# Causal attention in a four-sublayer kernel: scores of a pair of heads from 64 rows each

**Trace summary.** The page is one execution under the profiler, slowest core; times in us unless marked ns, Lnnn a source line. Parts: engine busy times, 40 slices in busy tenths (PEclk is TensorE's granted clock), DMA queues, the critical chain, the costliest instruction groups (busy, mean ns, idle before and its releaser), DMA issues. The chain is left out here.

```text
span 588.4 us, 7223 instructions; the slowest of 8 cores (576.0 to 588.4 us)
## 1 busy us (share of the span) xinstructions
PE 439.5 (75%) x2630; PEld 254.6 (43%) x2630; DVE 391.0 (66%) x653; ACT 243.4 (41%) x422; POOL 215.7 (37%) x205
## 2 busy tenths in 40 slices
PE   0095077799988797799423745779998899999977
PEld 0032033345455465434121223334686566666656
DVE  5886688923687786666969599540627965657643
ACT  4512242431044546646455792721113333443431
POOL 4685411500844375481643322020405732233300
PEclk9999579788865555578856777789998989999999
DMA  7980003000093000160075000039333100000001
GB/s 209 316 209 0 0 1 41 1 0 0 2 282 131 19 2 3 56 232 0 0 229 198 0 2 1 2 105 333 65 72 75 69 1 0 2 2 1 1 1 36
DMA packets 11943, 39.66 MB, mean 67 GB/s; under 512 B 4164, under 2 KB 6596, under 8 KB 10244
## 3 DMA queue, kind: packets, MB, share of 16 engines
q1 hardware_dynamic: 11620, 33.96, 19.4%
q10 hardware_dynamic: 288, 5.24, 2.6%
HBM read 35.33 MB, written 0.72 MB: 61 GB/s over the span
## 5 line engine op out<-in xcount | busy, mean ns | idle before, releaser
L568 PE MATMUL m_bank<-cin,big 128*128 128x512 f32 (+1 forms) x136 | 71.2, 680 | 54.6 <-ACT work L808 24.1
L568 PEld LDWEIGHTS m_bank<-cin,big 128*128 128x128 f32 (+1 forms) x136 | 27.9, 214 | 95.0 <-issue 60.1
L1874 POOL TENSOR_SCALAR work<-work,a_total 128x128 f32<-128x128 f32 (+1 forms) x64 | 35.9, 561 | 70.1 <-DVE a_total L1927 69.9
L1838 ACT ACTIVATE work<-a_bank,a_nmax 128x128 f32<-128x128 f32 (+1 forms) x64 | 33.8, 528 | 64.4 <-DVE a_nmax L1922 64.2
L1922 DVE TENSOR_REDUCE a_nmax<-a_bank 128x1 f32<-128x128 f32 (+1 forms) x64 | 31.0, 486 | 30.2 <-PE a_bank L1734 29.3
L1733 PE MATMUL a_bank<-a_keys,a_q 128*128 128x128 f32 (+3 forms) x128 | 48.1, 462 | 2.7 <-ACT work L1838 2.7
L220 DVE TENSOR_TENSOR_SCAN work<-dve_bank,work 128x512 f32<-128x512 f32 x32 | 37.8, 1208 | 8.2 <-POOL work L165 8.2
L220 DVE TENSOR_TENSOR_SCAN work<-dve_bank,edges,work 128x512 f32<-128x512 f32 x32 | 39.7, 1272 | 0.6
L1776 PE MATMUL a_bank<-a_q,big 128*128 128x256 f32 x128 | 33.9, 392 | 2.0 <-ACT a_q L1826 2.0
L1112 DVE TENSOR_TENSOR m_late<-m_late,dve_bank 128x512 f32<-128x512 f32 x32 | 21.6, 674 | 18.3 <-ACT m_late L874 18.3
L149 ACT ACTIVATE work<-work 128x512 f32<-128x512 f32 x16 | 10.0, 627 | 55.9 <-POOL work L176 55.9
(11 more groups left out here) (300 smaller groups left out, 1022.8 us busy)
## 6 DMA issues: line engine op xcount, KB each, us to landing
big<-in_w1T SPq DMA_DIRECT2D x1, 4096.0 KB, 21.1
work<-in_w2T SPq DMA_DIRECT2D x2, 2048.0 KB, 9.2
wq<-in_wq SPq DMA_DIRECT2D x1, 4096.0 KB, 19.8
big<-in_wo ACTq DMA_DIRECT2D x1, 4096.0 KB, 22.7
big<-in_winT SPq DMA_DIRECT2D x1, 2688.0 KB, 17.7
big<-in_winT SPq DMA_DIRECT2D x1, 2048.0 KB, 20.3
m_wout<-in_woutT SPq DMA_DIRECT2D x1, 2048.0 KB
m_y<-in_fT SPq DMA_DIRECT2D x4, 256.0 KB, 5.2
```

The lines of the kernel that those rows point to most:

```text
L568: mm = nc.tensor.matmul(out[0:width, :], win[:, i, first:first + width], cin[:, i, :], start=(i == 0), stop=(i == CT - 1))
L1838: nc.scalar.activation(probs[:, n % NP_, 0:w], bank[n % 3][:, 0:w], ACT.Exp, bias=nmax[:, n % 8:n % 8 + 1], accum_out=total[:, n % 8:n % 8 ...
L1874: nc.gpsimd.tensor_scalar(probs[:, n % NP_, 0:w], probs[:, n % NP_, 0:w], total[:, n % 8:n % 8 + 1], 1.0, ALU.mult, ALU.mult).then_inc(poo ...
```

**Old kernel.**

| | before |
|---|---|
| time, median of 3 | 587.55 us (587.33 to 591.7) |
| profiled execution, its own time | 590.22 us |
| its span on the slowest core (core 3) | 588.4 us |
| spans of the 8 cores | 576.0 to 588.4 us |
| mean granted TensorE clock, cores 0 to 3 / 4 to 7 | 0.825 / 0.846 of full |
| TensorE busy in the span | 439.5 us (75%) |
| VectorE busy | 391.0 us (66%) |
| ScalarE busy | 243.4 us (41%) |
| GpSimd busy | 215.7 us (37%) |
| first and last score matmul start | 447.5 and 555.3 us |

**Reference program.**

```python
x = x + L0_attn(L0_cond(x, f, f))
x = x + L0_ffn(L0_cond2(x, f, f))
x = x + L1_attn(L1_cond(x, f, f))
x = x + L1_ffn(L1_cond2(x, f, f))

def L1_attn(x, Wq, Wk, Wv, Wo):
    q = apply_rope(heads(x @ Wq), pos)             # 32 heads of 64
    k = apply_rope(heads(x @ Wk), pos)             # 8 heads, each used by 4 query heads
    v = heads(x @ Wv)
    scores = einsum('bhqd,bhkd->bhqk', q, repeat(k, 4)) / sqrt(64)
    scores = where(causal, scores, finfo.min)
    attn = softmax(scores, axis=-1)
    return merge(einsum('bhqk,bhkd->bhqd', attn, repeat(v, 4))) @ Wo
```

**Change tried.** The scores of steps n and n+1 are made together: two matmuls, one contracting partitions 0 to 63 and one 64 to 127, into two banks, and then the two mask matmuls. For that the order of the steps is (head pair, t, par) where it was (head pair, par, t), the keys are stored once per pair of key heads without zeros, and the four `pt` buffers hold two pairs of heads where three were used in rotation. A pair of steps now waits until the exponential of step n-2 is done; before, step n waited for that of step n-3. The memset of `keys` is gone, and one add writes the rotated keys where two did.

```diff
-        keys = sb("keys", [P, KVH, S])
+        keys = sb("keys", [P, KVH // 2, S])
         values = sb("values", [P, TT, C])
         work = k.work
-        pt = [work[:, 4 * i:4 * i + 4, :] for i in range(3)]
+        pt = [work[:, 4 * i:4 * i + 4, :] for i in range(3)] + [sb("turned", [P, TT, S])]
         probs = work[:, 12:12 + NP_, :]
...
         out_ps = bank[6:8]
+        def step(n):
+            return n // 8, n % 8 // 2, n % 2
         w_landed = sem("w_landed")
...
-            def scores(n):
-                u, t = n // TT, n % TT
-                i, par = u // 2, u % 2
-                kv = 2 * (i // 2) + par
+            def both_scores(n):
+                i, t, _ = step(n)
                 if n == 0:
                     pe.wait_ge(w_landed, W_LANDED)
-                    pe.wait_ge(pool_zero, 2)
-                    pe.wait_ge(dv_k, 8)
-                if t == 0 and par == 0:
+                    pe.wait_ge(pool_zero, 1)
+                    pe.wait_ge(dv_k, 4)
+                if t == 0:
                     pe.wait_ge(dv_rot, i + 1)
-                if n >= 3:
-                    pe.wait_ge(act_exp, n - 2)
+                if n >= 2:
+                    pe.wait_ge(act_exp, n - 1)
                 w = (t + 1) * P
-                nc.tensor.matmul(bank[n % 3][:, 0:w], q[:, i, t * P:(t + 1) * P], keys[:, kv, 0:w], start=True, stop=False)
-                nc.tensor.matmul(bank[n % 3][:, t * P:w], k.identb[:, :], causal[:, :], start=False, stop=True).then_inc(pe_s, 1)
+                for par in range(2):
+                    rows = slice(64 * par, 64 * par + 64)
+                    nc.tensor.matmul(bank[(n + par) % 3][:, 0:w], q[rows, i, t * P:(t + 1) * P], keys[rows, i // 2, 0:w], start=True, stop=False)
+                for par in range(2):
+                    nc.tensor.matmul(bank[(n + par) % 3][:, t * P:w], k.identb[:, :], causal[:, :], start=False, stop=True).then_inc(pe_s, 1)
             def turn(n):
-                t = n % TT
+                t = step(n)[1]
                 pe.wait_ge(pool_p, n + 1)
...
                         mm = nc.tensor.matmul(bank[5][64 * par:64 * par + 64, j * P:S], values[:, j, kv * HD:(kv + 1) * HD],
-                                              pt[(2 * i + par) % 3][:, j, j * P:S], start=(j == 0), stop=(j == TT - 1))
+                                              pt[(2 * i + par) % 4][:, j, j * P:S], start=(j == 0), stop=(j == TT - 1))
                 mm.then_inc(pe_o, 1)
...
             for n in range(NS + LAG + 2):
-                if n < NS:
-                    scores(n)
+                if n < NS and n % 2 == 0:
+                    both_scores(n)
                 if 0 <= n - LAG < NS:
...
         def _(pool):
-            nc.gpsimd.memset(keys[:, :, :], 0.0).then_inc(pool_zero, 1)
             nc.gpsimd.memset(zero[:, :], 0.0).then_inc(pool_zero, 1)
...
             v.wait_ge(w_landed, W_LANDED)
-            v.wait_ge(pool_zero, 2)
             link = Link(v, dv_norm, 5, 0)
...
                 if g == 0:
-                    for h in range(2):
-                        r = slice(64 * h, 64 * h + 64)
-                        nc.vector.tensor_tensor(keys[r, 2 * i + h, :], kraw[r, i, :], swapped[0][r, i, :], ALU.add).then_inc(dv_k, 1)
+                    nc.vector.tensor_tensor(keys[:, i, :], src, swapped[0][:, i, :], ALU.add).then_inc(dv_k, 1)
                 else:
...
-                u, t = n // TT, n % TT
+                i, t, par = step(n)
                 v.wait_ge(pe_t, n + 1)
-                if u >= 3 and t == 0:
-                    v.wait_ge(pe_o, (u - 3) // 2 + 1)
-                nc.vector.tensor_copy(pt[u % 3][:, 0:t + 1, t * P:(t + 1) * P],
+                if i >= 2 and n % 8 == 0:
+                    v.wait_ge(pe_o, i - 1)
+                nc.vector.tensor_copy(pt[(2 * i + par) % 4][:, 0:t + 1, t * P:(t + 1) * P],
                                       bank[3 + n % 2][:, 0:(t + 1) * P].rearrange("p (j e) -> p j e", e=P)).then_inc(dv_pt, 1)
```

More of the change, by code:

```diff
@@ L1829, in _ @@
             for n in range(NS):
-                w = (n % TT + 1) * P
+                w = (step(n)[1] + 1) * P
                 act.wait_ge(dv_max, n + 1)
```

**Predicted.** TensorE was taken to set the pace of the 64 steps from about 475 us on. Overlap saving 13 or 7 us less 2 for the tighter wait gave 5 to 11 us, taken as 10: 578 us, range 571 to 587.

**After the run.** Change in run time: -0.55%.

The changed kernel takes 585.35 us, the median of 11 executions (583.81 to 586.92), against 588.38 for the kernel before, measured in turn with it. The ratio is 0.9945, with a 95% interval of 0.9928 to 0.9961: faster by 0.55%, where 1.7% was forecast. On a second chip the ratio was 0.996 (0.994 to 0.998).

A forecast was written before the change was run, and what follows sets the result against it.

The forecast's parts named there:

- the steps in which TensorE is the limit: 64 steps, from about 475 us on: TensorE busy 14.63 of 15 us; about 50 steps, 25 pairs, to save 13 or 7 us.
- The overlap: Paired score matmuls: full overlap saves 0.53 us a pair, 13 us in all; partial overlap 0.27 a pair, 7 us.
- the 64-row matmuls of the first sublayer: L739: 1024 matmuls at 298 ns in 20.8 busy us, taken as evidence that 64-row matmuls run beside each other.
- the weighing: Weighing matmuls of two heads: 4.2 us one after the other, taking 2.37, taken as evidence that the scores overlap almost fully.
- The pair's tighter wait: Next pair needs first step's maximum and exponential, about 1.3 us; 0.3 us a round of eight steps, some 2 us off.
- The strongest way to the other side: Wait for the exponential opens about 0.7 us in each of 32 pairs: 22 us against 13 saved, 596 us; slower 0.09.
- The change leaves that stretch alone: In 460 to 475 us VectorE is full, 13.98 of 15 us, TensorE has slack; the change was to leave it alone.
- Memset and second key add: Removed from engines that TensorE does not wait for while it projects queries; counted as nothing.

**Why the prediction was right in its direction and wrong in its size.**

Forecast were 578 us, 10 us less; measured were 3.0 us less, 585.35 us, still inside the range of 571 to 587.

**The main cause of the outcome.** On the core read here (core 3, first chip) the 64 steps became 5.9 us shorter. Behind the first 16 of them 101.21 us became 91.46, a gain of 9.8; in the first 16, 20.37 us became 24.25, a loss of 3.9. The gain is the overlap of two score matmuls less a price of the form: a 64-row score among 128-row matmuls costs TensorE about 0.2 us by itself. Put into the old kernel alone, with the old order and no overlap, it made the kernel 2.9% slower (607.62 us beside 591.39). The loss is mainly the pair's wait for the exponential, 7.9 us where the old kernel waited 2.7 us, in a stretch that the forecast had left untouched.

The forecast's 10 us were all to come from the steps in which TensorE is the limit, and 9.8 came behind the first 16. Two errors cancelled there, which was luck: the form took back some 5 us that the sum did not have, and TensorE's waits, for which it took off 2 us, became 1.7 us shorter. The 7 us that are missing in the time are the 3.9 at the start and some 3 us outside the steps, whose cause stays open.

**The overlap (right).** The forecast said that a pair saves its second head's streaming, 0.53 us, 13 us in 25 pairs. The records of a pair of 256 columns take 0.70 us together where one head took 0.60, and one 64-row head alone takes 0.70 too, so the overlap is complete. With the mask matmul put between the two heads, so that they can't overlap, the steps behind the first 16 took 105.7 us where the changed kernel took 91.5. These 14.2 us in 24 pairs, 0.59 a pair, are a little over the forecast, since a pair also changes form once where two single scores change it twice.

**The price of the form (missing: a step that failed).** The sum had no term for it. It reasoned from the 64-row matmuls of the first sublayer and from the weighing, which overlap among themselves, and not from what stands between them and their neighbours. In the 512-column step the mask's weight load, which had run 0.43 us ahead of its matmul, began only after the scores had streamed, and the step took 1.12 us to the transposes where it had taken 0.92. The Trainium skill, "TensorEngine Tiling (Array Packing)", section Key Properties, says that changing the tiling mode, and not only the tile, drains TensorE; the trace agrees, with that 0.20 us. Each pair goes from 128 rows to 64 and back once. The sum closes with it: 24 pairs save 0.53 us each, 12.7 us, less 0.2 us each, 4.9, which leaves 7.8 us; TensorE's busy time behind the first 16 steps fell by 8.0 us, from 94.1 to 86.1. With one 64-row score at a time it rose by 9.9 us in those 48 steps.

**The pair's tighter wait (there in kind, and not in sum).** The forecast took off 2 us for it in the steps where TensorE is the limit. Behind the first 25 us TensorE waited 2.4 us for the exponential in the changed kernel, in two places, and none in the old one; in exchange its waits for VectorE and for ScalarE's copies of the weighed heads fell from 7.0 to 2.9 us. Over the rounds the wait cost nothing. The strongest way to the other side, 0.7 us in every pair and 596 us, did not come.

**"The change leaves that stretch alone" (wrong).** This is the step that failed beside the missing price, and by the time the larger miss: 3.9 us. The forecast took the first 25 us of the steps as VectorE's, where TensorE has slack, and so as untouched. But there the pair's wait is longest. A view of the waits of TensorE in those 25 us, on core 3, of the changed kernel and then of the old one:

```profile
PE a_bank L1739 <- ACT work L1845: 7.9, 7, 3.6
```

```profile
PE a_bank L1733 <- ACT work L1838: 2.6, 1, 2.6
```

The old kernel ran three scores ahead (128, 256 and 384 columns) and waited once. The changed one runs one pair of 128 columns ahead, and then waits before each of the next pairs, because at first no transposes, and no projections yet, are there to fill the time. The timeline of PE on core 3 of the changed kernel:

```profile
445.71 0.49 PE L1739 MATMUL a_bank<-a_keys,a_q 64*128 64x128 f32 x4
...
450.01 1.23 PE L1739 MATMUL a_bank<-a_keys,a_q 64*128 64x256 f32 x4 [3.59 <-ACT work L1845]
...
452.57 1.65 PE L1739 MATMUL a_bank<-a_keys,a_q 64*128 64x384 f32 x4 [1.01 <-ACT work L1845]
...
455.80 2.08 PE L1739 MATMUL a_bank<-a_keys,a_q 64*128 64x512 f32 x4 [1.03 <-ACT work L1845]
...
459.79 0.49 PE L1739 MATMUL a_bank<-a_keys,a_q 64*128 64x128 f32 x4 [0.94 <-ACT work L1845]
```

From 450 to 458 us the pairs take 1.23, 1.65 and 2.08 us where they take 0.70, 0.92 and 1.13 at full clock. The windows of the same core show the clock:

```profile
452.00:460.00 8.00, 5.46 (x19) 2.21 (x20) 3.78 (x13) 3.27 (x11) 2.50 (x5) 0.57 0.38 139
460.00:468.00 8.00, 6.71 (x46) 3.57 (x46) 7.02 (x19) 3.22 (x12) 7.10 (x9) 1.00 0.00 0
```

It is 0.57 where the old kernel, on the third chip, had 0.89 in the same window. On the first chip TensorE's busy time in the first 16 steps fell from 17.7 to 16.3 us, 1.4 us, and its idle time rose from 2.7 to 8.0, 5.3 us. An estimate from these numbers: the eight pairs should have saved 2.6 us at an unchanged clock (0.53 less 0.2 each), so the lower clock took some 1.2 us and the waits 5.3. When two of VectorE's rotations were moved out of the way, the waits fell by 1.8 us and the first 16 steps by 0.7 to 1.2. Between two kernels without overlap, alike but for the pair and its wait, the one that issues pairs took 36.4 us for the first 16 steps and the one that issues single heads 34.0. No run took the wait or the low clock away alone.

**Memset and second key add (not contradicted).** They were counted as nothing. With both put back the ratio was 0.9928 (0.9900 to 0.9955), which overlaps the changed kernel's 0.9928 to 0.9961 and, on a second chip, 0.994 to 0.998; an effect of up to some 2 us is not excluded.

**Outside the steps (nothing forecast, cause open).** By the mean of the cores the steps are 5.8 us shorter on the first chip (121.2 to 115.4 us), and the time is 3.0 us shorter. A cause would be that the change lowers the clock outside the steps. The runs speak against it. On the fourth chip the changed kernel with two rotations moved took 55.3 to 58.0 us for its projections, and the old one 55.2 to 57.9 on cores 0 to 3; the spans there were 580.5 and 586.9 us by the mean of these cores. On the third chip, with memset and adds back, the mean clock of the projections was 0.91 where the old kernel had 0.92. The part behind the steps took 19.2 to 19.9 us in the changed kernel and its variants and 18.0 to 20.0 in the old one. Over the executions on the second chip the mean granted clock of the cores was 0.804 to 0.811 for the changed kernel and 0.816 to 0.823 for the old one, but this mean has the steps in it: on the third chip it was 0.94 in the steps of the kernel with memset and adds back, and 0.99 in those of the old one. What takes up to 3 us between the steps and the time on the first chip was not found; projections and the part behind move by as much between two profiles of the old kernel (56.9 and 60.3 us, 19.7 and 18.0).

**What to carry to other kernels.**

Matmuls on 64 rows gained only among themselves here: count a change of form into them and out of them for each group (0.2 us a group in this kernel). A group of two still gained, and a single one lost; larger groups were not run. Issuing two steps as one also shortens how far the engine can run ahead; look for the place where it has nothing else to do, which is the start of a loop, however much slack that stretch shows on average. A wait there can cost more than its length where the clock falls after it.

**What was not expected of the hardware.**

With 64-row scores one at a time, TensorE was busy in 8.00 of 8.00 us, window after window, and its granted clock stayed at 0.50 (1.2 GHz) for about 23 us. The same kernel with 128-row scores had it back at 1.00 (2.4 GHz) after some 4 us. Nor did a wait come before the fall there: on core 3 TensorE had, by its records, been busy for all but 0.1 us since the first score when the clock went from 0.81 to 0.50. The Trainium skill, "TensorE: Matmul & The Clock Gate", section "What's actually happening", says that the clock is set by how busy TensorE has been recently; by the records of this case busy time alone does not decide it, and here the measurement decides. What does decide it was not shown. From the 25th to the 57th step both ran at 1.00 on the core read here, so the price of the low clock lies in the start: 31.2 us against 20.4 for the first 16 steps.
